# Expert loop of the last layer: the second weight matrix of each tile issued by ScalarE's queue instead of SyncE's

**Trace summary.** One profiled execution on the slowest core, in us unless ns is written; L12 is line 12 of the kernel. 1 busy time (PEld: TensorE's weight loads), 2 busy tenths in 40 slices (PEclk: granted clock), 3 DMA queues, 4 the chain that ended last, 5 costly groups with the idle time before them and its releaser, 6 DMA issues. The chain is left out here.

```text
span 1045.5 us, 12232 instructions
## 1 busy us (share of the span) xinstructions
PE 592.3 (57%) x3375; PEld 481.9 (46%) x3383; DVE 620.0 (59%) x1878; ACT 376.8 (36%) x1017; POOL 416.4 (40%) x448
## 2 busy tenths in 40 slices
PE   1950341788885411757019013849994333699965
PEld 1420341576665311656014012637773232699965
DVE  2589437688885440745577984245997548244433
ACT  3565443233342400535352005441111511355522
POOL 2005231455553323645350103139991311577621
PEclk9985555899998555979559556968996555799986
DMA  5600000000000004978100000000000000899934
GB/s 204 176 1 0 1 1 0 0 1 1 1 1 1 1 18 130 299 251 269 47 1 0 0 0 1 1 0 1 1 0 1 23 18 0 297 331 317 323 115 121
DMA packets 48291, 77.25 MB, mean 74 GB/s; under 512 B 5416, under 2 KB 29488, under 8 KB 48096
## 3 DMA queue, kind: packets, MB, share of 16 engines
q1 hardware_dynamic: 43088, 61.44, 18.3%
q0 software_dynamic: 4848, 10.75, 3.1%
q10 hardware_dynamic: 288, 4.28, 1.0%
HBM read 61.58 MB, written 14.87 MB: 73 GB/s over the span
## 5 line engine op out<-in xcount | busy, mean ns | idle before, releaser
L219 POOL TENSOR_TENSOR RSTD<-VPE,MHALF 128x4 f32<-128x4 f32 x72 | 82.1, 1140 | 293.3 <-DVE VPE L173 247.2
L255 PE MATMUL PS<-W,XNW 128*128 128x128 f32 x128 | 33.1, 410 | 191.1 <-ACT XNW L240 101.9
L255 PEld LDWEIGHTS PS<-W,XNW 128*128 128x128 f32 x128 | 21.8, 208 | 200.4 <-ACT XNW L240 189.9
L1966 DVE SCALAR_TENSOR_TENSOR x_GG<-PS,x_W,x_GE 128x128 f32<-128x128 f32 x156 | 44.0, 345 | 67.7 <-ACT x_GE L1932 67.6
L1888 PE MATMUL PS<-x_XT,x_W 128*128 128x128 f32 x624 | 78.4, 280 | 0.0
L1888 PEld LDWEIGHTS PS<-x_XT,x_W 128*128 128x128 f32 x624 | 75.2, 197 | 0.0
L240 ACT ACTIVATE XNW<-X,NMR,RSTD 128x128 f32<-128x128 f32 x128 | 52.7, 481 | 37.5 <-POOL NMR L221 37.5
L1646 POOL TENSOR_TENSOR h_PR<-h_QK 128x1024 f32<-128x1024 f32 x32 | 61.0, 1927 | 6.6 <-ACT h_QK L1617 6.6
L1586 PE MATMUL PS<-h_PR,W 128*128 128x256 f32 x256 | 62.2, 398 | 1.3 <-POOL h_PR L1646 1.3
L1932 ACT ACTIVATE x_GE<-PS,x_W 128x128 f32<-128x128 f32 x156 | 44.6, 368 | 50.0 <-PE PS L1888 50.0
L1586 PEld LDWEIGHTS PS<-h_PR,W 128*128 128x128 f32 x256 | 48.3, 196 | 15.2 <-POOL h_PR L1646 5.2
(11 more groups left out here) (391 smaller groups left out, 1774.4 us busy)
## 6 DMA issues: line engine op xcount, KB each, us to landing
x_W<-in_l3w SPq DMA_DIRECT2D x39, 512.0 KB, 4.1
m_WE<-in_l1w SPq DMA_DIRECT2D x46, 321.0 KB, 4.1
x_W<-in_l3w SPq DMA_DIRECT2D x39, 260.0 KB, 5.6
W<-in_pack ACTq DMA_DIRECT2D x1, 3603.5 KB
b_rows<-ZERO SPq DMA_DIRECT2D x1, 2967.0 KB, 17.1
m_XB<-b_rows SPq DMA_DIRECT2D x23, 129.0 KB, 4.1
x_YR<-y_rows SPq DMA_DIRECT2D x8, 256.0 KB, 4.8
s_rows<-ZERO SPq DMA_DIRECT2D x1, 1518.0 KB, 7.6
```

Source lines behind the costliest of these rows:

```text
L219: c.nc.gpsimd.tensor_tensor(c.RSTD[:, sl, :], c.VPE[:, sl, :], c.MHALF[:, 0:GT], ALU.pow).then_inc(c.rstd_ready, 1)
L255: last = c.nc.tensor.transpose(bank[:, P * j:P * j + P], c.XN[:, GT * g + j, :], c.w("ident"))
L1966: nc.vector.scalar_tensor_tensor(GG[i % 2][:, k, :], x1_bank[i % 2][:, NSL * k:NSL * k + NSL], W2[i % NB][:, KC * D + k:KC * D + k + 1], G ...
```

**Starting point.**

- median of three runs: 1049.7 us (1044.71 to 1053.59)
- profiled execution: 1047.37 us, span 1045.5 us
- TensorE matmul busy: 592.3 us (57%)
- VectorE busy: 620.0 us (59%)
- ScalarE busy: 376.8 us (36%)
- GpSimd busy: 416.4 us (40%)
- W1 loads of the last layer: x39, 512.0 KB each, median 4.1 us from issue to landing
- W2 loads of the last layer: x39, 260.0 KB each, median 5.6 us from issue to landing

**Reference program.**

```python
routing_probs = jax.nn.softmax(router_logits, axis=-1)
top_k_probs, top_k_indices = jax.lax.top_k(routing_probs, TOP_K)
top_k_probs = top_k_probs / jnp.sum(top_k_probs, axis=-1, keepdims=True)
expert_mask = jnp.sum(jax.nn.one_hot(top_k_indices, E, dtype=x.dtype) * top_k_probs[..., None], axis=-2)
output = jnp.zeros_like(x)
for e in range(E):
    x12 = jnp.einsum('bsd,df->bsf', x, W1[e]) + b1[e]
    x1, x2 = jnp.split(x12, 2, axis=-1)
    g = x1 * gelu_kernel(x2)
    y = jnp.einsum('bsf,fd->bsd', g, W2[e]) + b2[e]
    output = output + y * expert_mask[:, :, e][:, :, None]
```

**Modification.** SyncE issues only the W1 loads. ScalarE issues the W2 loads, each with the same waits for the buffer and a register load of the expert's number of its own: five ahead of its first copy, then the one for tile i+5 in its iteration i, behind the copy for tile i+1 and ahead of the diagonal and of GELU of tile i. Buffers, semaphores and counts are as before.

```diff
@@ -1867,8 +1867,6 @@
                     e = sp.value_load(s.expert[0:1, 0, i:i + 1], min_val=0, max_val=E8 - 1)
                     sp.dma_start(W1[i % NB][:, :], w1_dram[bass.ds(e, 1), :, :].rearrange("o p f -> p (o f)"))\
                         .then_inc(w_loaded[i % NB], 16)
-                    sp.dma_start(W2[i % NB][:, :], w2_dram[bass.ds(e, 1), :, :].rearrange("o p f -> p (o f)"))\
-                        .then_inc(w_loaded[i % NB], 16)
 
             @block.tensor
             def _(pe):
@@ -1916,10 +1914,23 @@
                         act.wait_ge(h_made, i - 1)
                     nc.scalar.activation(XT[i % 2][:, :], turn_bank[i % 2][:, 0:NSL], ACT.Copy).then_inc(x_copied, 1)
 
+                def down_weights(i):
+                    if i >= NB:
+                        act.wait_ge(y_made, i - NB + 1)
+                        act.wait_ge(g_ready, KC * (i - NB + 1))
+                    e = act.value_load(s.expert[0:1, 0, i:i + 1], min_val=0, max_val=E8 - 1)
+                    act.dma_start(W2[i % NB][:, :], w2_dram[bass.ds(e, 1), :, :].rearrange("o p f -> p (o f)"))\
+                        .then_inc(w_loaded[i % NB], 16)
+
+                act.wait_ge(s.experts_ready, 1)
+                for i in range(NB - 1):
+                    down_weights(i)
                 copy(0)
                 for i in range(NTL):
                     if i + 1 < NTL:
                         copy(i + 1)
+                    if i + NB - 1 < NTL:
+                        down_weights(i + NB - 1)
                     if i < 2 * NT_TILES:
                         ins = nc.scalar.activation(DG[:, i, :], w("ident"), ACT.Copy,
                                                    scale=x.share[:, i // NT_TILES, i % NT_TILES:i % NT_TILES + 1])
```

**Forecast.** The prediction took a closed loop of waits through ScalarE, 3.48 us a tile against TensorE's 2.79, to bound the expert loop. The 0.69 more over 33 tiles, 23 us, plus 2 for semaphore steps, gave 1074 us, range 1060 to 1088.

**Outcome.** The edit cost 2.5% of the run time.

The changed kernel takes 1072.97 us in the median of four runs (1072.77 to 1079.92), against 1048.26 us before (1044.71 to 1053.59, four runs). The ratio is 1.0247, with a 95% interval from 1.0186 to 1.0309. The kernel has become slower by 24.7 us: that it is slower lies well outside the interval, that it is slower by over 2% does not quite. The ratios of this document are those on record for the runs, and they are not the quotients of the medians printed beside them (here 1072.97 / 1048.26 = 1.0236).

A forecast was written before the change was run, and what follows sets the result against it.

The forecast's parts named there:

- TensorE set the pace before, and weights were not short: Last layer's expert loop: TensorE busy all of each 10 us, 2.79 us a tile; weights come early enough.
- The new wait closes a loop that is longer than TensorE's 2.79 us a tile: ScalarE's wait for down(i-1) ahead of GELU(i), for 33 tiles: a round of 3.48 us, 0.69 more a tile.
- The sum: All parts of one round, from end of down(i-1) to end of down(i): 3.48 us against 2.79.
- The wait with the register load and moves: On ScalarE after the end of down(i-1): 0.85 us, taken from SyncE's time for the same work.
- The diagonal: The diagonal's copy on ScalarE, behind the DMA issue: at most 0.42 us a round.
- The tail of down: End of the round on TensorE: the last quarter of down(i), 0.27 us.
- Issue: ScalarE's issuing of the W2 load in each round: 0.34 us.
- The way from the first GELU to the last product: Part of the round from GELU's start to the last product ahead of down(i): 1.60 us.
- TensorE's clock: In the expert loop TensorE would still be busy nearly 80% of the time and keep its clock.
- The start: Five loads ahead of ScalarE's first copy: about 5 us, hidden behind gathers and first weights to within 1 us.
- The way to no change: ScalarE does register load and issue in under 0.9 us; kernel stays at about 1050 us; chance within 1% 0.10.
- case on the far side: An issue on ScalarE slower by half a microsecond more would give 1090 us.

**Why the prediction was right.**

The main cause of the 24.7 us is a loop of waits that the change closed in ScalarE's program order. For 33 tiles ScalarE waits, ahead of GELU of tile i, for down of tile i-1 (the product with the second weight matrix, which TensorE runs behind up, the product with the first, of tile i), and then does a register load, a DMA issue and the diagonal before GELU may start. All of it stands between two downs. A round of this loop takes 3.57 us (as read in one place; the median of the rounds with a diagonal is 3.55), while TensorE alone needs 2.79 us a tile. The same load put behind GELU gave 1050.55 us, a ratio to the kernel before of 1.0004 (0.9979 to 1.0028), with a round of 2.79 us.

- **TensorE set the pace before, and weights were not short.** Right. TensorE was without gaps in the loop before (92 matmuls in 10 us), and after the change it did 71 while DMA was less busy (0.79 against 0.97). The Trainium skill, "DMA: Bandwidth & Descriptors", section "Issuing engines are not separate DMA queues", says that issuing from several engines saves only the issuing sequencer's time, because the same 16 DMA engines move the bytes. The traces are in line with it, but they do not test it alone: with the second queue and the wait already met the loop kept its 2.79 us a tile and was not faster, yet in this loop TensorE set the pace and not the transfers.
- **The new wait closes a loop that is longer than TensorE's 2.79 us a tile.** Right, and the runs show how: the wait becomes costly only with what stands behind it. From GELU's start to the end of down it is 1.57 + 0.55 = 2.12 us, so 2.79 - 2.12 = 0.67 us after the end of a down are free. With the wait alone 0.04 + 0.31 = 0.35 us were used (wake-up, diagonal), and the kernel took 1048.69 us, ratio 1.0005. With wait and register load 0.58 + 0.31 = 0.89 us were used, 0.22 over what is free; the round was 3.00 us, 0.21 longer than before, and the kernel took 1054.78 us, ratio 1.0066. With the issue as well 1.14 + 0.31 = 1.45 us were used, 0.78 over, and the round was 3.57 us. Load and issue with a wait already met (each load one tile nearer) took 1049.80 us, ratio 1.0011 (0.9985 to 1.0036). Neither half, the wait or load and issue, costs anything alone that could be measured, and together they cost 24.7 us.
- **The sum.** It gave 3.48 us a round against the 3.57 measured, and 23 us plus 2 for semaphore steps. The loop behind its start grew by 25.0 us. The terms missed one by one and offset one another, so that the sum came so close is in part luck. The wait with the register load and moves was taken from SyncE as 0.85 us and measured 0.72. The diagonal was bounded at 0.42 and cost 0.31, since GELU starts while the diagonal still runs. The tail of down was put at one quarter, 0.27 us, and measured 0.55, since what lies between VectorE's last product and that quarter was left out: 0.28 us a round, 9 us over 33 tiles, where the sum allowed 2 us for all such steps. Issue was 0.34 forecast and 0.42 with the hand-over. The way from the first GELU to the last product was 1.60 forecast and 1.57 measured. The last two such tiles, which have no diagonal, took 3.31 us a round, 0.26 less.
- **TensorE's clock.** Right. TensorE was forecast to be busy nearly 80% of the loop and to keep its clock. It was busy 85% of the 10 us from 946 to 956 us. It did 71 matmuls against 92, 77% as many, and was granted 1.00, the 2.4 GHz level, in the windows from 906 to 1036 us of the span.
- **The start.** ScalarE's five issues ahead of its first copy were forecast at about 5 us and as hidden to within 1 us. The size came true, but by another way than the one feared. They took 4.66 us, and ScalarE's first copy still came 5.15 us after the first gather's issue, against 4.97 before. But the second gather came later: the second transpose, which waits for it, started 8.41 us after the first gather's issue, against 6.68 before. The two other kernels in which ScalarE issued the W2 loads showed 7.94 (one tile nearer) and 7.82 (behind GELU), the two in which SyncE issued both 6.35 and 6.52. The first down came 14.00 us after the first gather's issue, against 13.06 before, 0.94 us later. In the other four the same distance is 13.89 and 13.68 us with both queues, 12.98 and 13.03 with one. That both queues filled the DMA engines sooner and so delayed the gather fits these numbers, but no run isolated it.
- **The way to no change**, that ScalarE would do load and issue in under 0.9 us, did not come about: from the end of down to the diagonal it was 1.14 us, and 0.67 including the diagonal would have been needed, so 0.67 - 0.31 = 0.36 for load and issue. The prediction's 0.9 us was too generous: 2.79 - 1.60 - 0.27 = 0.92 leaves out the diagonal. Its case on the far side, 1090 us, lay outside its own range of 1060 to 1088, and nothing like it came about.

**What to carry to other kernels.**

Before moving a DMA issue to another engine, ask which event its buffer wait needs and when that event comes in that engine's round. Work in its idle time was free here, 1.1 us of it a tile, but the same work behind a wait for the consumer lay on the path and cost 0.78 us a tile. Put the load where its wait has been met, behind the work that feeds the consumer or one tile nearer: both took the loss back to within what could be measured (ratios 1.0004 and 1.0011). Add up the whole loop of waits against the pace of the busiest engine, since only what exceeds it is paid.

**What the runs showed of the hardware.**

- Reading one number from SBUF into a register of ScalarE, with its range check, took 0.58 - 0.04 = 0.54 us after a wait (the way from the end of down to the diagonal with the load and without it), of which the load instruction itself was 0.28 us. The Trainium skill, "DMA: Bandwidth & Descriptors", section "Latency and other measured facts", gives a floor of about 600 ns for such a load. The 0.54 us with its register operations are near it and below it; the measurement decides.
- A DMA issue on ScalarE costs more than its row of 0.38 us: the kernel that waits and loads the register without issuing had a way from the end of down to the diagonal that was 1.14 - 0.58 = 0.56 us shorter. The two instructions that prepare its address are 0.04 and 0.03 us of that.
- In each of the three kernels with W2 issued by ScalarE the first down came 13.7 to 14.0 us after the first gather's issue, in the three with both loads issued by SyncE 13.0 to 13.1 us. One trace of each shows it, and its cause was not isolated.
